# Attention beside a quantised FFN: residual formed with the normalisation, P V chunks in the order 3, 2, 0, 1

## The edit

The residual x + xn (and, for even tiles, the FFN's bias) is formed by VectorE or GpSimd (`res`) while a chunk is normalised, in the buffer that held x. For chunk 3 that buffer is `ACC` itself; for the others the residual is stored to `hX` in the place of xn, and loaded into `ACC` (`accld`) once the sum of the chunk before has been stored. The FFN's first addition is then an addition like the others, for even and odd tiles. P V takes the chunks in the order 3, 2, 0, 1; chunk 0's even results are added to `ACC` from PSUM by VectorE, the odd ones go through a scaled copy by ScalarE and an addition by GpSimd. The reloads of x and `hX` and their additions in the P V stage are gone, and `hF` has five buffers instead of three.

```diff
-for _c in range(4):
+OC = (3, 2, 0, 1)
+for _c in OC:
     for _dt in range(ND):
         GROUPS.append(("O", _c, _dt))
...
-PT = [(c, j) for c in range(4) for j in range(4 * c + 4)]
+PT = [(c, j) for c in OC for j in range(4 * c + 4)]
...
             act.append((n + 1, "f2", n))
-            if k > 0:
-                pool.append((n + 2, "acc", n))
+            pool.append((n + 2, "acc", n))
...
                 sp.append((n + 3, "accst", ci * ND + g))
+                sp.append((n + 11, "accld", ci * ND + g))
...
-            u = a * ND + b
-            ld = GEND[q - 1] - 12
-            if a == 0:
+            if a > 0:
+                sp.append((GEND[q - 1] - 12, "hfld", (a, b)))
+                sp.append((at["oev", (a, b)] + 1.5, "ost", (a, b)))
+            elif b % 2 == 1:
                 act.append((t, "oz", b))
-                t0 = max(t, SLOT2[3 * NF, b] + 1) + 3
-                (dve if b % 2 == 0 else pool).append((t0, "o0add", b))
-                ld = GEND[GIDX["O", 1, b] - 1] - 2
-                (dve if b % 2 == 0 else pool).append((max(ld + 8.5, t0 + 1.3), "x0add", b))
-            else:
-                sp.append((ld + 0.2, "hfld", u))
-                pool.append((ld + 8, "ht", u))
-                sp.append((at["oev", u] + 1.5, "ost", u))
-            sp.append((ld, "hrld", u))
-            pool.append((ld + 6, "hx", u))
+                pool.append((t + 1.5, "ozadd", b))
...
+    ACC = sb("ACC", ACC_AT, [128, ND, CW], F32)
+    XT = [[sb(f"XT{c}{i}", G_AT[c] + 2048 * i, [128, CW], F32) for i in range(2)] * 4 for c in range(3)]
+    XT.append([ACC[:, i, :] for i in range(ND)])
...
+        def res(p):
+
+            c, dt = 3 - p // ND, p % ND
+            w.wait_ge(v_set, 3)
+            w.wait_ge(v_xn, p + 1)
+            vector.scalar_tensor_tensor(XT[c][dt][:], XN[c][p % 2][:], B2[:, dt:dt + 1], XT[c][dt][:],
+                                        ALU.add, ALU.add).then_inc(v_res, 1)
...
-            if k == 0:
-                w.wait_ge(d_acc[g], 16 * ci)
-                w.wait_ge(v_xu, ND)
-                w.wait_ge(p_f, n + 1)
-                vector.tensor_scalar(ACC[:, g, :], PB[ffn_bank(n)][:], sc, B2[:, g:g + 1], ALU.mult,
-                                     ALU.add).then_inc(v_f2, 1)
+            if K == 0:
+                w.wait_ge(v_res, g // 2 + 1)
+            elif k == 0:
+                w.wait_ge(d_acc[g], 32 * ci)
             else:
                 w.wait_ge(v_f2, n_f2(K - 1, g))
...
-        def oev(u):
-            c, dt = divmod(u, ND)
+        def oev(c, dt):
             q = GIDX["O", c, dt]
             w.wait_ge(v_rz, 1)
-            f = HFR[(u - ND) % 3]
-            w.wait_ge(g_ht, u - ND + 1)
+            done["o"] += 1
+            if c == 0:
+                f = ACC[:, dt, :]
+                w.wait_ge(d_acc[dt], 96)
+                w.wait_ge(v_f2, done["f2"])
+                done["o0"] = done["o"]
+            else:
+                i = HIDX[c, dt]
+                f = HFR[i % 5][:]
+                w.wait_ge(d_hf[i % 5], 16 * (i // 5 + 1))
             w.wait_ge(p_a, q + 1)
-            vector.scalar_tensor_tensor(f[:], PB[att_bank(q)][:], RZ[:], f[:], ALU.mult,
+            vector.scalar_tensor_tensor(f, PB[att_bank(q)][:], RZ[:], f, ALU.mult,
                                         ALU.add).then_inc(v_o, 1)
...
+        def res(p):
+            c, dt = 3 - p // ND, p % ND
+            w.wait_ge(v_xn, p + 1)
+            gpsimd.tensor_tensor(XT[c][dt][:], XN[c][p % 2][:], XT[c][dt][:], ALU.add).then_inc(g_res, 1)
+
+        def ozadd(dt):
+            w.wait_ge(a_oz, dt // 2 + 1)
+            w.wait_ge(d_acc[dt], 96)
             w.wait_ge(g_acc, done["acc"])
-            gpsimd.tensor_tensor(ACC[:, dt, :], ACC[:, dt, :], OZ[dt][:], ALU.add).then_inc(g_oz, 1)
+            gpsimd.tensor_tensor(ACC[:, dt, :], ACC[:, dt, :], OZ[dt // 2 % 2][:], ALU.add).then_inc(g_oz, 1)
             done["oz"] += 1
...
+        def accld(i):
+            ci, dt = divmod(i, ND)
+            w.wait_ge(d_acc[dt], 32 * ci + 16)
+            w.wait_ge(d_res[dt % 2], 16 * 4 * (ci + 1))
+            sync.dma_start(out=ACC[:, dt, :], in_=hX_h[2 - ci, dt]).then_inc(d_acc[dt], 16)
...
-        for p in range(ND):
-            xnst(p)
-            if p in (4, 5):
-                xnat(p + 2)
+        xnat(6)
+        xnat(7)
```

More of the change, by code:

```diff
@@ L135, in gend @@
     return GEND[GIDX[kind, a, b]]
-PT = [(c, j) for c in range(4) for j in range(4 * c + 4)]
+PT = [(c, j) for c in OC for j in range(4 * c + 4)]
+HIDX = {cd: f for f, cd in enumerate((c, dt) for c in OC if c > 0 for dt in range(ND))}
 PIDX = {cj: m for m, cj in enumerate(PT)}
@@ L220, in timetable @@
         extra += [(t, "xu", p), (t + 0.1, "xn", p), (t + 0.2, "col", p)]
+        if p % 2 == 0:
+            extra.append((t + 0.3, "res", p))
     for q, (kind, a, b) in enumerate(GROUPS):
@@ L231, in timetable @@
             extra.append((t, "vadd", (a, b)))
-        elif kind == "O" and a > 0:
-            extra.append((t - 1, "oev", a * ND + b))
+        elif kind == "O" and (a > 0 or b % 2 == 0):
+            extra.append((t - 1, "oev", (a, b)))
     for u in range(8, 16):
@@ L251, in timetable @@
         pool.append((t + 2, "hs", p))
-        sp.append((t + 1.5, "xnst", p))
         pool.append((t + 4.5, "xl", p))
-        t = max(t + 8, at["col", p] + 1.5)
+        if p % 2 == 0:
+            r = at["res", p]
+        else:
+            r = t + 5.8
+            pool.append((r, "res", p))
+        sp.append((r + 2, "rst", p))
+        t = max(t + 8, at["col", p] + 1.5, r + 1.5)
         act.append((t, "hh", p))
@@ L314, in timetable @@
             t = exp_at(39) + 20 + m
[L315 to L318, removed]
+        elif m < 16:
+            t = gend("V", 15, 1) + 1 + 2 * (m - 8)
         elif m < 32:
-            t = 1686 + 5 * (m - 24)
+            t = gend("O", 3, 1) + 8 * (m - 16)
         else:
-            t = max(1730, gend("O", 1, 7) + 1) + 5 * (m - 32)
+            t = gend("O", 3, 7) + 1 + 5 * (m - 32)
         sp.append((t, "pld", m))
@@ L391, in build_nc @@
     PP = [sb(f"PP{i}", P_AT[i], [128, 2, CW], BF16) for i in range(32)]
-    OZ = [sb(f"OZ{i}", R_AT[3] + 2048 * i, [128, CW], F32) for i in range(ND)]
     W_AT = [R_AT[0], R_AT[1], R_AT[2], BB_AT]
@@ L422, in build_nc @@
     BVB = sb("BVB", ST_AT + 4096, [128, D], F32)
-    HRR = [sb(f"HRR{i}", ST_AT + 8192 + 2048 * i, [128, CW], F32) for i in range(2)]
-    HFR = [sb(f"HFR{i}", ST_AT + 2048 * i, [128, CW], F32) for i in range(3)]
+    HFR = [sb(f"HFR{i}", ST_AT + 2048 * i, [128, CW], F32) for i in range(5)]
     YP = [sb(f"YP{i}", YP_AT + 2048 * i, [128, CW], F32) for i in range(2)]
@@ L428, in build_nc @@
     Y = [sb(f"Y{i}", Y_AT + 2048 * i, [128, 2, CW], BF16) for i in range(2)]
-    ACC = sb("ACC", ACC_AT, [128, ND, CW], F32)
     H = sb("H", H_AT, [128, ND, 2, CW], BF16)
@@ L476, in build_nc @@
     TMP += [small(f"TMP{i}", [128, CW]) for i in (2, 3)]
-    HXR = [small(f"HXR{i}", [128, CW]) for i in range(2)]
+    OZ = [small(f"OZ{i}", [128, CW]) for i in range(2)]
     PB = [nc.alloc_psum_tensor(f"PB{i}", [128, CW], F32).ap() for i in range(8)]
@@ L508, in build_nc @@
     v_set, v_wq, v_ac, v_bn, v_st = sem("v_set"), sem("v_wq"), sem("v_ac"), sem("v_bn"), sem("v_st")
-    v_n, v_xu, v_xn = sem("v_n"), sem("v_xu"), sem("v_xn")
+    v_n, v_xu, v_xn, v_res = sem("v_n"), sem("v_xu"), sem("v_xn"), sem("v_res")
     v_col, v_dg = sem("v_col"), sem("v_dg")
     v_f1, v_f2, v_b, v_mx, v_gm = sem("v_f1"), sem("v_f2"), sem("v_b"), sem("v_mx"), sem("v_gm")
-    v_wv, v_v, v_zs, v_rz, v_o, v_oz, v_x0 = (sem("v_wv"), sem("v_v"), sem("v_zs"), sem("v_rz"),
-                                              sem("v_o"), sem("v_oz"), sem("v_x0"))
+    v_wv, v_v, v_zs, v_rz, v_o = (sem("v_wv"), sem("v_v"), sem("v_zs"), sem("v_rz"),
+                                  sem("v_o"))
     g_wk, g_wq, g_hl, g_hs, g_xl = sem("g_wk"), sem("g_wq"), sem("g_hl"), sem("g_hs"), sem("g_xl")
-    g_yl, g_acc, g_hx = sem("g_yl"), sem("g_acc"), sem("g_hx")
-    g_mask, g_gm, g_v, g_pl, g_ht, g_oz, g_x0 = (sem("g_mask"), sem("g_gm"), sem("g_v"), sem("g_pl"),
-                                                 sem("g_ht"), sem("g_oz"), sem("g_x0"))
+    g_yl, g_acc, g_res = sem("g_yl"), sem("g_acc"), sem("g_res")
+    g_mask, g_gm, g_v, g_pl, g_oz = sem("g_mask"), sem("g_gm"), sem("g_v"), sem("g_pl"), sem("g_oz")
     def n_f1d(K, g):
@@ L527, in n_acc @@
     def n_acc(K, dt):
-        ci, fc = divmod(K, NF)
-        return ci * 4 * (NF - 1) + (fc - 1) * 4 + dt // 2 + 1
+        return K * 4 + dt // 2 + 1
     def n_mask(j, c):
@@ L542, in build_nc, with n_o @@
     STATS = [slice(12, 16), slice(8, 12), slice(0, 8)]
-    def n_hx(u):
-        return 2 * u + 1 if u < ND else 2 * (u - ND) if u < 2 * ND else u
+    def n_o(c, dt):
+        if c == 0:
+            return 2 * ND + dt // 2 + 1
+        return HIDX[c, dt] + 1 + (ND // 2 if c == 1 else 0)
     def ffn_bank(n):
@@ L671, in att_free @@
```

(165 more changed lines are left out.)

6 lines of the change are left out of this document (2 added, 4 removed).

## The computation

```python
xn = layernorm(x)                           # x: 8 x 2048 x 1024, f32
q, k, v = xn @ Wq + bq, xn @ Wk + bk, xn @ Wv + bv
s = where(causal, q @ k.T / 32, -1e30)
e = exp(s - max(s over all t, s))           # one maximum and one sum per batch element
attn = (e / sum(e)) @ v
h = layernorm(xn) * gamma + beta
y = silu(h @ dequant(fc1_q) + fc1_bias)     # 1024 -> 4096, a scale per 128 rows and column
z = y @ dequant(fc2_q) + fc2_bias           # 4096 -> 1024
out = x + attn + xn + 0.5 * z
```

## Baseline

| what | value |
|---|---|
| time, median of 3 runs (lowest to highest) | 1758.83 us (1757.02 to 1758.88) |
| the profiled execution: its own time, its span | 1756.1 us, 1754.5 us |
| TensorE busy | 1678.3 us (96%) |
| VectorE, GpSimd, ScalarE busy | 1294.8, 1091.7, 911.2 us |
| moved by DMA | 227.43 MB, mean 130 GB/s |

### One profiled run, no edit

One profiled execution on the slowest core, in us unless ns is written; L12 is line 12 of the kernel. 1 busy time (PEld: TensorE's weight loads), 2 busy tenths in 40 slices (PEclk: granted clock), 3 DMA queues, 4 the chain that ended last, 5 costly groups with the idle time before them and its releaser, 6 DMA issues.

```text
span 1754.5 us, 31711 instructions; the slowest of 8 cores (1747.1 to 1754.5 us)
## 1 busy us (share of the span) xinstructions
PE 1678.3 (96%) x7869; PEld 783.2 (45%) x8028; DVE 1294.8 (74%) x1805; ACT 911.2 (52%) x1407; POOL 1091.7 (62%) x889
## 2 busy tenths in 40 slices
PE   3899989999999999999999999999998899999998
PEld 1444434444445444444444444444444344444443
DVE  6778988878676997677776777677675676776665
ACT  2345666676554554445444878786444233333333
POOL 2653666667454686455455677777565696666666
PEclk9899999999999999999999999999999899999999
DMA  7517544455425342123226333433116574533223
GB/s 215 166 61 230 200 162 164 163 174 179 150 103 171 109 139 67 49 83 117 71 71 181 100 110 118 132 118 112 49 37 208 173 215 139 175 94 115 81 83 102
DMA packets 115278, 227.43 MB, mean 130 GB/s; under 512 B 14496, under 2 KB 21664, under 8 KB 115104
## 3 DMA queue, kind: packets, MB, share of 16 engines
q1 hardware_dynamic: 115104, 225.40, 40.3%
HBM read 161.39 MB, written 63.96 MB: 128 GB/s over the span
## 4 chain that ended last, share of the span: by engine, by line
PE 88%; DVE 3%; DMA 2%; issue 2%; POOL 2%; ACT 1%; SPq 0%; DVEq 0%; POOLq 0%; ACTq 0%
PE PB L650 12%; PE PB L639 12%; PE PB L640 12%; PE PB L648 12%; PE PB L710 10%; PE PB L728 9%; PE PB L697 9%; PE PB L747 8%; PE PB L575 5%; DMA HXR<-hX 2%; DVE YP L1128 1%; PE PB L585 1%; POOL HRR L1359 0%; DMA XNAT<-x 0%; DVE ROWS L1056 0%
## 5 line engine op out<-in xcount | busy, mean ns | idle before, releaser
L1332 POOL TENSOR_TENSOR ACC<-ACC,TMP 128x512 f32<-128x512 f32 x496 | 636.0, 1284 | 455.6 <-ACT TMP L854 454.7
L1128 DVE SCALAR_TENSOR_TENSOR YP<-PB,CST,YP 128x512 f32<-128x512 f32 x896 | 670.1, 748 | 216.7 <-PE PB L640 173.8
L854 ACT ACTIVATE TMP<-PB,CST 128x512 f32<-128x512 f32 x496 | 339.8, 685 | 651.4 <-PE PB L650 631.2
L1146 DVE SCALAR_TENSOR_TENSOR ACC<-PB,CST,ACC 128x512 f32<-128x512 f32 x496 | 370.5, 747 | 174.0 <-PE PB L650 153.0
L639 PE MATMUL PB<-H,Q 128*128 128x512 bf16 x1004 | 381.7, 380 | 17.4 <-DVE ACC L1146 10.8
L650 PE MATMUL PB<-Y,Q 128*128 128x512 bf16 x1007 | 382.9, 380 | 5.6 <-POOL Y L1321 3.8
L640 PE MATMUL PB<-H,Q 128*128 128x512 bf16 x1003 | 381.1, 380 | 1.7 <-DVE YP L1128 0.7
L648 PE MATMUL PB<-Y,Q 128*128 128x512 bf16 x989 | 375.8, 380 | 4.6 <-DVE YP L1128 3.0
L747 PE MATMUL PB<-PP,VT 128*128 128x512 bf16 (+3 forms) x949 | 263.3, 350 | 0.5
L710 PE MATMUL PB<-XC,BT 128*128 128x512 bf16 (+3 forms) x947 | 257.3, 347 | 0.7
L728 PE MATMUL PB<-WV,XC 128*128 128x512 bf16 x749 | 242.3, 379 | 0.8
(11 more groups left out here) (97 smaller groups left out, 1325.2 us busy)
## 6 DMA issues: line engine op xcount, KB each, us to landing
Q<-hq SPq DMA_DIRECT2D x192, 256.0 KB, 3.0
QST<-q SPq DMA_DIRECT2D x64, 512.0 KB, 4.8
hq<-Q SPq DMA_DIRECT2D x64, 256.0 KB, 2.4
XNAT<-x SPq DMA_DIRECT2D x16, 512.0 KB, 7.4
WST<-wqk SPq DMA_DIRECT2D x16, 512.0 KB, 8.9
XT<-xT SPq DMA_DIRECT2D x32, 256.0 KB, 4.7
hX<-XN SPq DMA_DIRECT2D x32, 256.0 KB, 2.3
HRR<-xT SPq DMA_DIRECT2D x32, 256.0 KB, 3.9
```

The costliest lines, as they stand in the source:

```text
L854: scalar.activation(TMP[u % 4][:], PB[ffn_bank(n)][:], AF.Identity, scale=sc).then_inc(a_f2, 1)
L1128: vector.scalar_tensor_tensor(YP[K % 2][:], PB[ffn_bank(n)][:], S1[:, k * 8 + g:k * 8 + g + 1], YP[K % 2][:], ALU.mult, ALU.add).then_inc( ...
L1146: vector.scalar_tensor_tensor(ACC[:, g, :], PB[ffn_bank(n)][:], sc, ACC[:, g, :], ALU.mult, ALU.add).then_inc(v_f2, 1)
L1332: gpsimd.tensor_tensor(ACC[:, g, :], ACC[:, g, :], TMP[u % 4][:], ALU.add).then_inc(g_acc, 1)
```

## A guess before measuring

TensorE was taken as the bound, 96% busy. 1758.8 us less 15.6 us for stops and slow clock, plus 1 us for the earlier residual, made 1744 us, 8 in 10 between 1738 and 1752.

## On the chip

New time over old: 1.0093, so slower.

The changed kernel takes 1775.25 us (median of 4 runs, 1773.19 to 1776.18) against 1758.86 us before: ratio 1.0093, 95% interval 1.0076 to 1.0111, some 16 us slower. The prediction was 1744 us, faster. In the group of the last two experiments some runs of both kernels had two to four cores at a lower clock, which makes its intervals wide, so for these two the runs without such cores are given too.

What follows compares the result with a forecast made beforehand.

Steps and rivals of the forecast that it cites:

- 15.6 us won: At the first P V chunks: both TensorE stops and the slow clock behind them go, saving 15.6 us.
- 1 us lost: At the start: forming the residual earlier, 16 VectorE and 16 GpSimd operations, costs 1 us.
- the two stops in P V: TensorE idle at 1352.5 to 1360 and 1382.5 to 1390 us, behind reloads and GpSimd sums; both should go.
- 10.6 us of idle time: In the two P V stretches TensorE works 2.33 and 2.04 of 7.5 us each: 10.6 us idle.
- 5 us of low clock: After each P V stop, 14 and 16 matmuls are missing at 0.18 us, about 5 us together.
- spread over stages with slack; I allow 1 us: Residual formed earlier by 16 VectorE and 16 GpSimd operations in stages with slack: 1 us at the start.
- The rival named for slower: Three chunk boundaries: sum's store and residual's reload stall 5.5 us plus 2.5 us clock each, 24 us, 1768 us; slower 0.08.

Runs made afterwards that it cites:

- the last two experiments: Changed kernel with chunk 2's x loads 14 tiles ahead: 1774.93 and 1775.56 us at full clock; changed kernel with all five edits: 1747.96 to 1749.53 us.

## Afterwards

### Why the prediction was wrong

The main cause of the slower kernel is the residual formed early: 12 to 16 us are lost at the start and while chunk 2 is normalised, where the prediction allowed 1 us. All times below are lags behind the kernel before at the same FFN step, medians of the eight cores, one trace of each kernel.

The forecast of 1744 us was 15.6 us won and 1 us lost. The trace has 17.5 us lost at the end, 32.1 us off: 14.9 us of it at the start, 9.4 us in a new stop, 6.7 us from the first two chunk boundaries on, and 1.1 us of gain that did not come. So the residual is the largest part, and with it alone set right the kernel would still not have been faster.

**What was said of the two stops in P V was right.** The prediction read 10.6 us of idle time and 5 us of low clock from the stretch in which x and the normalised chunk were reloaded, and expected 15.6 us from taking the reloads away. In the changed kernel 14.5 us come back there, though a new stop at the third chunk boundary (0.2 to 3.5 us, by core) lies in the same stretch. With every added cost narrowed or moved (the residual's additions cut to 16 of 512 columns on both engines, the reloads at the boundaries likewise, one load moved in the queue, chunk 2's x loaded earlier) it is 15.0 us from the beginning of P V to the end, TensorE is busy 59.69 of 60 us there at full granted clock, and the kernel, which leaves nearly all of the residual out, takes 1748.0 to 1749.5 us, faster than before. The order 3, 2, 0, 1 and adding from PSUM have no visible cost of their own. That the sum fits to 1 us is partly luck: the 5 us for the clock took 42 matmuls for a full stretch, and the full stretches around it have 36 to 46, which would give 4 to 6 us.

**The step that failed is "spread over stages with slack; I allow 1 us".** No row was read for that slack. Over the whole run VectorE is 74% busy; in the 160 us from 125 us on it was busy 137.83 us before the change already, and the additions went into its in-order list ahead of work that TensorE waits for. Between 100 and 136 us the chain of waits, which had been TensorE's matmuls, now runs mostly through VectorE. The lag is 3.7 us at the first FFN step and 15.9 us at step 16 (12.5 to 15.9 in the changed kernel and two variants that left this part alone). With VectorE's and GpSimd's additions both cut to 16 columns it was 6.4 us, and the time some 6 us less than the change's; with VectorE's alone 11.6 us, too near the 12.5 us to count as a gain. Cutting the columns does not take the cost out, since VectorE's additions wait for GpSimd's operations at either width: 1.64 us at the start, 1.12 us with 16 columns, against 0.74 and 0.23 us where GpSimd does nothing beside them. With the residual cut and chunk 2's x loaded earlier 4.1 us remain; whether these are still the additions' wait is open.

**Part of it was the queue.** A residual is stored as soon as it is formed, and the store, waiting for it, stood in front of the next load of x; VectorE waited 4.4 us for x instead of 1.4 us (median of the cores). With these loads 9 tiles earlier that wait was gone on all cores, and the lag at step 16 fell from 15.9 to 8.9 us. The whole time stayed at 1775 us, since the gain was lost again at the chunk boundaries; why there is open.

**A new stop took the place of the old ones.** This was not foreseen: with chunk 3 first, the first load of a stored FFN sum moves to before the end of V, waits there for the buffer, and holds the one in-order queue for 18.2 us, with the FFN's weights behind it. That costs 9.4 us; with the load moved behind V, 0.7 us.

**The rival named for slower was right in place, not in mechanism.** The prediction feared that the store of a sum and the reload of a residual at each boundary would come too late for the next addition, 24 us in all, and thought the slack would hold. It held for the additions: a reload lands in 7.0 us, and TensorE's stops at the boundaries name the FFN's weights, one load of which took 9.3 us beside the reloads, against a median of 2.9 us. From the first boundary on 1.9 us are lost, from the second 4.8 us. With the reloads narrowed to 16 columns the second costs nothing and the third has no stop; the first still loses 2.6 us, TensorE waiting 1.6 us for VectorE there in place of the weights, so at the first boundary the bytes are not the whole cause.

The sum, in the changed kernel's own trace: 15.9 + 1.9 + 4.8 + 9.4 - 14.5 make 17.5 us; the runs give 16.4 us.

### What to carry to other kernels

An operation moved out of a stage with stops must be priced in the stage it moves to, by that stage's busy share, its chain and what the other engines do beside it, not by the mean over the run. In an in-order queue, ask of every load that changes its place what it waits for there and what stands behind it. Loads that land in time for their own use can still delay those that TensorE waits for: taking the bytes away while keeping the loads tells the two apart. Narrowing an operation is no such test where it waits for another engine: look first at how its duration falls.

### What the runs showed of the hardware

A VectorE addition of two SBUF tiles, 128x512, took 0.74 us where GpSimd did nothing beside it, and 0.98 to 1.66 us where it met one of GpSimd's operations. In the changed kernel 14 of the 16 on the page's core met one that had started before, and each of the 14 ended 0.55 us behind it. Cut to 16 columns (VectorE's alone) the addition took 0.22 to 0.23 us by itself and 0.47 to 1.15 us in the 14 that met one, and each ended 0.03 to 0.04 us behind it, as at 121.25 us, when GpSimd's operation ended at 121.22 us. So the part that the width does not change is the wait for GpSimd's operation to end, about 0.9 us at the start. The Trainium skill, "SBUF — State Buffer", section "Who interferes with whom", says that a VectorE instruction with two SBUF inputs contends with a GpSimd instruction that reads SBUF, and that the later one is blocked until the other ends. The trace agrees, by these ends and by the wait that is the same for either width. No run moved the additions away from GpSimd's work, so what that would save in whole time is not shown.

Behind the stops in P V the granted clock fell to its lower level (1.2 of 2.4 GHz): before the change 28 matmuls ran in 7.08 us behind the first stop, where 42 ran in 7.45 us ahead of it. It stood at that level for 17.1 us of a core's time before, 27.3 us with the change and 6.8 us with all causes narrowed or moved (mean of the cores, spells that began between 85 and 1735 us, worked out from the granted clock of the traces).
